# One transformer layer on eight cores: value blocks moved forward, scores and norms respaced, gathered rows turned in pairs

### What is the reference?

```python
mod = (silu(c) @ wmod).reshape(4, 6, 1, 2048)
sa, ca, ga, sb, cb, gb = mod[:, 0], ..., mod[:, 5]
ga = (2 * (ga >= 0) - 1) * maximum(abs(ga), 0.25)     # gb likewise
h = layernorm(x) * (1 + ca) + sa
q, k, v = rope(h @ Wq.T + bq), rope(h @ Wk.T + bk), h @ Wv.T + bv   # 16, 8 and 8 heads of 128
feat(z) = concat(sin(p), cos(p)) / sqrt(128),  p = (z / max(|z|, 1e-6)) @ R.T
kv = einsum('bhsf,bhsd->bsfd', feat(k), v)            # summed over the heads of one token
x = x + ga * (einsum('bhsf,bsfd->bhsd', feat(q), kv) @ Wo.T + bo)
h = layernorm(x) * (1 + cb) + sb
scores = sigmoid(h @ gate_w.T); top 2 of 8 experts
routed[t] += w2[e] @ (silu(w1[e] @ r) * (w3[e] @ r)),  r = h[t] * score
x = x + gb * (routed + sw2 @ (silu(sw1 @ h) * (sw3 @ h)))
```

### What does the change do?

The blocks run key, key, query, value, value, query, query, query, with the value store and read-back eight steps earlier. The first sixteen scores take steps 56 to 62 in place of 56 to 61, the second sixteen 71 to 78 in place of 71 to 76. Norms are issued three steps apart at first and two at the end, and their transposes and gates come one step later. The output bias is cast into DRAM at the start and loaded by the plain queue. Gathered rows are turned from shared product 20 on, two tiles behind each product, in place of one from product 13 on; all gathers are issued behind the last shared weight loads.

```diff
-BLOCKS = [("wkt", 0), ("wkt", 1), ("wqt", 0), ("wqt", 1),
-          ("wvt", 0), ("wvt", 1), ("wqt", 2), ("wqt", 3)]
+BLOCKS = [("wkt", 0), ("wkt", 1), ("wqt", 0), ("wvt", 0),
+          ("wvt", 1), ("wqt", 1), ("wqt", 2), ("wqt", 3)]
...
-    SCORES.setdefault((56 if _a < 16 else 71) + (_a % 16) // 3, []).append(_a)
+    SCORES.setdefault(56 + (_a * 7) // 16 if _a < 16 else 71 + (_a - 16) // 2, []).append(_a)
...
-NORM_STEP = {77: 0, 79: 1, 81: 2, 83: 3, 85: 4, 88: 5, 92: 6, 96: 7}
-LAST = 100
+NORM_STEP = {77: 0, 80: 1, 83: 2, 86: 3, 89: 4, 92: 5, 94: 6, 96: 7}
+LAST = 101
...
-    if 0 <= s < 32:
+    if 0 <= s < 24:
         return s
-    if 48 <= s < 64:
+    if 40 <= s < 64:
         return s - 16
...
-FIRST_GATHER = 13
+FIRST_GATHER = 20
...
-S1_EARLY = {96: [0, 1], 97: [2, 3], 98: [4, 5]}
+S1_EARLY = {96: [0, 1], 97: [2, 3], 98: [4], 99: [5]}
...
+def gathers_at(k):
+    return range(max(0, 2 * (k - FIRST_GATHER)), min(NB, 2 * (k - FIRST_GATHER) + 2))
...
-                if 40 <= p < 48:
-                    t = p - 40
+                if 32 <= p < 40:
+                    t = p - 32
...
-                if p == 49:
-                    s.dma_start(slotd, dram["slot0"]).then_inc(slot0_st, 16)
-                    s.wait_ge(u_mm, 48)
-                    s.dma_start(rvj, dram["rvj"]).then_inc(rvj_ld, 16)
-                    s.dma_start(slotsrc, dram["slotsrc"]).then_inc(rvj_ld, 16)
-                if p == 47:
+                if p == 39:
                     s.wait_ge(v_st, 128)
+                    s.wait_ge(u_mm, 40)
...
                 if t == 2:
+                    s.wait_ge(u_q, 3 * 48)
+                    s.wait_ge(bo_st, 16)
+                    s.dma_start(bo_row, bod).then_inc(bo_ld, 16)
                     s.wait_ge(u_mm, STEPS)
...
+            g.dma_start(bod, dram["bo"]).then_inc(bo_st, 16)
...
-            g.wait_ge(u_mm, 48)
-            g.wait_ge(u_q, 3 * 48)
-            g.dma_start(bo_row, dram["bo"]).then_inc(bo_ld, 16)
+            g.wait_ge(u_mm, 40)
             g.dma_start(tris, dram["tri"]).then_inc(tri_ld, 16)
...
+            load_shared(g, 5)
+            load_first(g, 2)
+            load_shared(g, 6)
+            load_shared(g, 7)
             g.wait_ge(y1_v, 32)
             g.wait_ge(h2_st, 128)
             g.wait_ge(tabs_ld, 16)
-            for j in range(4):
-                gather(g, bounds, j)
-            load_shared(g, 5)
-            gather(g, bounds, 4)
-            gather(g, bounds, 5)
-            load_shared(g, 6)
-            for j in range(6, 10):
-                gather(g, bounds, j)
-            load_shared(g, 7)
-            load_first(g, 2)
-            for j in range(10, NB):
+            for j in range(NB):
                 gather(g, bounds, j)
...
-                if k >= FIRST_GATHER:
-                    pe_gathered(t, k - FIRST_GATHER)
-            for j in range(32 - FIRST_GATHER, NB):
-                pe_gathered(t, j)
+                for j in gathers_at(k):
+                    pe_gathered(t, j)
...
-                if p - 3 in NORM_STEP:
-                    pe_gate(t, NORM_STEP[p - 3])
+                if p - 4 in NORM_STEP:
+                    pe_gate(t, NORM_STEP[p - 4])
...
-                if p - 2 in NORM_STEP:
-                    pe_ln2(t, NORM_STEP[p - 2])
+                if p - 3 in NORM_STEP:
+                    pe_ln2(t, NORM_STEP[p - 3])
```

More of the change, by code:

```diff
@@ L240, in _build @@
     dmod = nc.dram_tensor("dmod", [6, D], F32, kind="Internal").ap()
+    bod = nc.dram_tensor("bod", [1, D], BF16, kind="Internal").ap()
     vscr = nc.dram_tensor("vscr", [TOWN, 1024], BF16, kind="Internal").ap()
@@ L302, in _build @@
         bo_ld = sem("bo_ld")
+        bo_st = sem("bo_st")
         x_ld = [sem("x_ld%d" % i) for i in range(8)]
@@ L543, in sync_prog @@
                         ).then_inc(v_ld, 16)
+                if p == 41:
+                    s.dma_start(slotd, dram["slot0"]).then_inc(slot0_st, 16)
+                    s.dma_start(rvj, dram["rvj"]).then_inc(rvj_ld, 16)
+                    s.dma_start(slotsrc, dram["slotsrc"]).then_inc(rvj_ld, 16)
             for t in range(4):
@@ L903, in pe_proj @@
                 t.wait_ge(u_ev, p - 1)
-            is_v = c in (4, 5)
+            is_v = c in (3, 4)
             for ic in range(NIC):
@@ L915, in pe_proj @@
             if is_v:
-                ins = t.matmul(P[p % 2], onesr[:], rowsA[0:1, (c - 4) * 512:(c - 3) * 512],
+                ins = t.matmul(P[p % 2], onesr[:], rowsA[0:1, (c - 3) * 512:(c - 2) * 512],
                                start=False, stop=True)
@@ L1231, in act_proj @@
             s.wait_ge(u_mm, p + 1)
-            if c in (4, 5):
-                s.copy(vtok[:, u * 1024 + (c - 4) * 512:u * 1024 + (c - 3) * 512],
+            if c in (3, 4):
+                s.copy(vtok[:, u * 1024 + (c - 3) * 512:u * 1024 + (c - 2) * 512],
                        P[p % 2]).then_inc(u_ev, 1)
@@ L1317, in scalar_prog @@
                         act_shared1(s, k // 2)
-                if p - 2 in NORM_STEP:
-                    act_t2(s, NORM_STEP[p - 2])
+                if p - 3 in NORM_STEP:
+                    act_t2(s, NORM_STEP[p - 3])
             s.wait_ge(gate_mm, 8)
@@ L1355, in scalar_experts @@
                     act_shared1(s, k // 2)
[L1356 to L1359, removed]
+                for j in gathers_at(k):
+                    act_gathered(s, j)
             s.wait_ge(tabs_ld, 16)
@@ L1624, in vector_experts @@
                     dve_shared1(v, k // 2)
[L1625 to L1628, removed]
+                for j in gathers_at(k):
+                    dve_gathered(v, j)
             v.wait_ge(tabs_ld, 16)
```

### Where does the old version spend its time?

How to read it: one execution, slowest core, us unless ns; L and a number is a source line. 1 busy time by engine, 2 the same in 40 slices (tenths; PEclk the granted TensorE clock), 3 DMA queues, 4 the chain that set the end, 5 groups by cost and what they waited for, 6 DMA issues and landing times.

```text
span 1974.0 us, 28067 instructions; the slowest of 8 cores (1941.7 to 1974.0 us)
## 1 busy us (share of the span) xinstructions
PE 1378.3 (70%) x8993; PEld 749.7 (38%) x8993; DVE 529.8 (27%) x1012; ACT 422.0 (21%) x742; POOL 334.1 (17%) x417
## 2 busy tenths in 40 slices
PE   0617888888566976767967888998992646357573
PEld 0613333343232433333545666666661213123230
DVE  1612656510354454431210101111010002113134
ACT  0511443411232222221211211221121111011110
POOL 1000000000000244414220011111100332213220
PEclk9757988898777987888979889999996778678785
DMA  9999886899907243255678898889889777896864
GB/s 196 187 169 169 148 142 114 135 166 177 105 0 169 46 170 139 64 117 120 171 160 139 155 180 145 145 151 151 150 146 203 192 140 217 174 196 184 208 191 156
DMA packets 78688, 300.57 MB, mean 152 GB/s; under 512 B 20740, under 2 KB 21188, under 8 KB 64608
## 3 DMA queue, kind: packets, MB, share of 16 engines
q0 software_dynamic: 42272, 218.35, 61.6%
q1 hardware_dynamic: 36288, 80.45, 13.9%
HBM read 443.91 MB, written 51.66 MB: 251 GB/s over the span
## 4 chain that ended last, share of the span: by engine, by line
PE 36%; DMA 36%; DVE 9%; issue 7%; POOL 4%; ACT 3%; SPq 3%; another core or an unknown queue 2%; DVEq 0%; ACTq 0%; POOLq 0%
DMA BIG<-w13p 12%; PE pb L1064 10%; DMA BIG<-w2p 7%; PE pb L912 6%; DMA BIG<-wmod 5%; PE pb L960 4%; PE pb L1021 4%; PE pb L1100 3%; DMA out<-BIG 2%; DMA BIG<-x1d 2%; SPq L540 2%; DVE SM L1461 2%; DMA ebc<-ebias 2%; PE pb L850 1%
## 5 line engine op out<-in xcount | busy, mean ns | idle before, releaser
L1064 PE MATMUL pb<-BIG 128*128 x2944 | 401.5, 277 | 61.9 <-DMA BIG<-w13p 59.2
L1064 PEld LDWEIGHTS pb<-BIG 128*128 128x128 bf16 x2944 | 288.3, 98 | 162.5 <-issue 84.1
L912 PE MATMUL pb<-BIG 128*128 128x512 bf16 x1024 | 267.7, 419 | 3.4 <-ACT BIG L1218 3.0
L1100 PE MATMUL pb<-BIG 128*128 x644 | 174.8, 411 | 127.1 <-DMA BIG<-w2p 109.1
L1598 DVE SCALAR_TENSOR_TENSOR SM<-pb,SM 128x128 bf16<-128x128 f32 x184 | 56.4, 347 | 418.8 <-ACT SM L1337 372.1
L912 PEld LDWEIGHTS pb<-BIG 128*128 128x128 bf16 x1024 | 103.3, 106 | 144.9 <-issue 59.5
L1100 PEld LDWEIGHTS pb<-BIG 128*128 128x128 bf16 x644 | 67.2, 104 | 221.0 <-issue 157.2
L774 POOL DMA_INDIRECT yd<-BIG,SM x92 | 92.4, 1004 | 317.3 <-ACT BIG L1373 303.8
L960 PE MATMUL pb<-BIG 128*128 128x512 bf16 x512 | 133.5, 415 | 8.6 <-DMA SM<-bo 8.6
L1373 ACT COPY BIG<-pb 128x512 f32<-128x512 f32 x92 | 53.7, 586 | 368.1 <-PE pb L1100 272.1
L753 POOL DMA_DIRECT2D BIG<-w13p x128 | 68.1, 546 | 364.6 <-PE pb L1064 345.4
(11 more groups left out here) (159 smaller groups left out, 1299.0 us busy)
## 6 DMA issues: line engine op xcount, KB each, us to landing
BIG<-w13p POOLq DMA_DIRECT2D x128, 512.0 KB, 20.5
BIG<-wmod POOLq DMA_DIRECT2D x24, 2048.0 KB, 20.0
BIG<-w2p POOLq DMA_DIRECT2D x32, 1024.0 KB, 32.3
BIG<-yd SPq DMA_DIRECT2D x64, 256.0 KB, 3.7
BIG<-xin SPq DMA_DIRECT2D x8, 1024.0 KB, 33.5
BIG<-wqt POOLq DMA_DIRECT2D x4, 2048.0 KB, 25.2
BIG<-wot POOLq DMA_DIRECT2D x4, 2048.0 KB, 20.0
BIG<-xown SPq DMA_DIRECT2D x8, 1024.0 KB, 4.9
```

Of the source, the lines that this page charges most:

```text
L912: ins = t.matmul(P[p % 2], lhs, rhs, start=(ic == 0), stop=(not is_v and ic == NIC - 1))
L1064: ins = t.matmul(P[q % 6][:, 256 * h:256 * h + 256], xgT(j)[:, ic * 128:(ic + 1) * 128], BIG[:, RING[r]:RING[r] + 4096][:, bass.ds(expert_ ...
L1100: ins = t.matmul(P[m % 5].rearrange("p (h x) -> p h x", h=2), hTr[hc][:, j * 128:(j + 1) * 128], wv[:, :, bass.ds(expert_at(t, i, eoff, j, ...
```

### How long did it take before?

| | before |
|---|---|
| time, median of 3 | 1964.47 us (1960.7 to 1965.63) |
| profiled execution | 1975.61 us, span 1974.0 us |
| TensorE busy | 1378.3 us (70%) |
| VectorE, ScalarE, GpSimd busy | 529.8, 422.0, 334.1 us |
| chain that ended last | PE 36%, DMA 36%, DVE 9%, issue 7% |

### What did the forecast say?

DMA engines were taken as the limit up to the last modulation product at 500 us, TensorE waiting behind. Projection -19, second norm -32 and gathers -5 summed to -56 us: 1909 us, range 1880 to 1942.

### What happened to the run time?

New time over old: 0.9856, so faster.

The time fell from 1965.05 to 1936.07 us (medians of 4 runs), a ratio of 0.9856 with a 95% interval of 0.9813 to 0.9900: 29 us faster, where 56 were forecast. Runs that a lower clock of a whole die disturbed are left out of all ratios here.

A forecast was written before the change was run, and what follows sets the result against it.

The forecast's parts named there:

- Second norm: Norm stage, 698 to 840 us: wider norm spacing cuts TensorE's 42.9 us wait for GpSimd adds; stage -32 us.
- the third step: Norm stage: one more step between norms (some 4.3 us) leaves 1 to 2 us of about 6 us wait per norm.
- The closer last norms: End of the norm stage: the last three norms stand closer together, which returns 4 us of the gain.
- The products that run faster without a stall: Norm stage: the first product after a stall (5.3 against 3.6 us) speeds up too; no total given.
- Projection: Projection stage: earlier value rows, plain bias copy and spread scores shorten waits; stage -19 us.
- The wait for the read-back values: Projection: value rows stored and read back eight steps earlier, so the 16.7 us wait should go.
- The 10 us that were to come back: Projection: earlier reads fall among the last modulation and query loads, which already stall TensorE; 10 us of gain lost.
- the bias row (-4): Projection: bias comes as a small plain copy behind the same VectorE work; about 4 of its 8.55 us go.
- the masks (-8): Projection: two scores in most steps put the last mask ahead of unit work; 8 of 23.3 us waits go.
- Gathers: Gather stage: the 12.97 us stall and four leftover turns go, a new stall appears; stage -5 us.
- The stall for the first gather: Gather stage: the 12.97 us stall goes; gathers issued behind the eighth shared load bring a new 8 us stall.
- The way to the other side: Read-back delays weight blocks, gathers set the pace (+25 us each), residual reload eats norm gain: 1990 us; slower given 0.07.

### Why was the prediction right in direction and twice too large?

The main cause of the gain is the respacing of the second layer norms. The kernel before with nothing but three steps between norms, and turns (the TensorE transposes of a tile) and gates a step later, took 0.9864 of its time [0.9824, 0.9904]; the whole change took 0.9856 [0.9813, 0.9900], 1965.05 to 1936.07 us. Before, TensorE stood some 6 us at each norm's turns for GpSimd's adds, 42.9 us in all; after, 5.0 us. Between the first such turn and the last output product the cores took 122.8 us before and 71.5 after. Idle time makes 28 us of this on the slowest cores. The rest is busy time, 87.9 to 64.8 us: with the stalls gone TensorE's granted clock there rose from 0.80 to 1.00, on the median of the eight cores too (0.96 with the norms alone), and 64 of the 478 instructions now fall outside this stretch. At the old mean of 0.183 us the 414 left would have kept it busy 75.8 us, so some 11 us are the clock's, by estimate.

Point by point, as the prediction summed it:

- **Second norm, forecast -32 us.** The mechanism was right: the third step covers the norm's way through VectorE, ScalarE and GpSimd. With the norms alone respaced, the stage, from the first output product to the ranks, gave -33.5 us (94.9 to 94.7, 122.8 to 73.3, 40.3 to 56.5), but by luck, as two terms were off in opposite ways. The closer last norms were to return 4 us and returned 16.2. The products that run faster without a stall were named without a size, and the stretch gave 49.5 us, part of it work that moved out of it. In the whole change the stage gave only -20.9, as the late scores took 13.3 back.
- **The 17.1 us at the end** are mostly order on TensorE. Closing up the last three norms put the seventh norm's turn behind a gate that waited 10.18 us for ScalarE and behind 16.4 us of shared products, and the last norm's adds need that turn done. With the turn moved ahead of the shared products and the gate behind them, the way from the last output product to the ranks fell from 57.4 to 44.1 us and the ratio from 0.9856 to 0.9778 [0.9759, 0.9798]. The prediction had counted norms there and not what stands between them in TensorE's queue.
- **The 13.3 us ahead of the first norm** come from the late scores, which the prediction put at nothing. Spread to step 78 they reach past the first norm of step 77, and the load of the norm's modulation rows waits for the last score's product with the values. VectorE then waited 10.26 us for that load, and TensorE 12.18 us for a copy on ScalarE that stood behind the norm. Putting the scores back in steps 71 to 76 took this stretch from 108.2 to 94.4 us; adding the spread to the norms alone took it from 94.7 to 108.6. On the middle core of the timed runs (the median of the eight spans) it arrives: norms alone gave 32.5 us there, norms with late scores 19.6. In the time, that of the slowest core, it does not show, and why is open: norms with late scores took 0.9866 [0.9836, 0.9896], the norms alone 0.9864, and the changed kernel with the scores put back 0.9824 [0.9723, 0.9925].
- **Projection, forecast -19 us.** It shrank by 14.4 us between the two traces, and by some 9 against two more traces with the old projection (447.6 and 448.8 us). The wait for the read-back values went; it was 16.7 us on the core that the prediction read, and 10.6 to 17.3 us on the eight. The 10 us that were to come back did not: the wait for modulation weights fell from 16.7 to 12.5 us, and a new one for query weights took 4.9. The terms for the bias row (-4) and the masks (-8) did not come either, so that the sum is near is luck. TensorE's wait for the bias load went from 8.55 us to 9.37: it can still be issued only when VectorE has done with the rotary tables, whose place it takes, and in the chain it then took 7.86 us to land, where it had taken 6.72. The masks' wait went from 23.3 to 22.3 us: the first mask of a step still stands behind the unit work of the step before on VectorE, and 16 of the 22.3 us are two waits of 8.79 and 7.24 us, where that work takes in the inverse of four norms (one reciprocal of 3.34 us).
- **That the early values' saving reaches the end** was taken for granted. Moved alone, they gave 1.0008 [0.9978, 1.0038]; beside the respaced norms they took the ratio from 0.9864 to 0.9778 [0.9747, 0.9808]. On the middle core the two agree better, 5.8 and 4.3 us. Why nothing shows on the slowest core when they stand alone is open. In its one profiled execution two cores lost 14 us again in the gathers, at a granted clock of 0.81 that no other core of any kept trace shows.
- **Gathers, forecast -5 us.** From the ranks to the last gathered turn next to nothing changed: +20.2 us to the first and -22.1 from the first to the last; the hand-over to the experts behind them took 2.8 us more. The stall for the first gather fell from 12.97 to 7.58 us, as forecast (8). Missed was that the second of each pair of gathered tiles waits some 0.8 us for ScalarE to empty the banks of the first, 8.9 us in all.
- **The way to the other side**, 1990 us through slower weight loads, gathers as the pace and a late reload of residual rows, did not come: TensorE's waits for modulation weights between 250 and 1150 us were 16.7 us before and 12.5 after, and those for gathers fell.

The forecast of -56 us and the measured -29 differ in every stage: in the traces the norm stage gave 11 us less than forecast, the projection 5 and the gathers 6. The largest piece is the 13.3 us of the late scores, put at nothing. The order of TensorE's work at the end cost another 13, shown by moving the seventh norm's turn. The norms and early values by themselves are already ahead of the whole change, 0.9778 against 0.9856.

### What carries over to other kernels?

When one chain is spread over more steps, look at what then overlaps it: a load or a copy that was released just before the chain began may now be released inside it. Close spacing at the end of a pipeline is paid for in the order of the in-order queues, so put the instruction that releases another engine's next work ahead of filler work that nobody waits for. And a saving measured in one stretch of one trace is not yet a saving in the time of the slowest core: measure the part alone and beside the others, and compare the middle core as well as the slowest. Where stalls go, look at the granted clock too, for busy time can shrink with them.

### What had not been expected of the hardware

- Fully busy, TensorE did 529 products in 85 us at a granted clock of 0.81 and, on the same core of the kernel before, 580 in 75.4 busy us at 0.96; two cores of eight showed it in the same stage of the same program, and no other core in the eight kept traces has a clock of 0.81 on record.
- During the shared products behind the routing TensorE stood up to 3.5 us at a time with no wait that the profile shows, 0 to 12.8 us in all, differing from core to core of one execution. What it waits for was not tried.
